# A four-layer conditional residual stack: other sums and another order of work in the last two tiles

## What was changed

Layer 3 of tile 30 sums in psZ and layer 2 of tile 31 in psY (everywhere else as before). TensorE's first half of layer 3 of tile 30 waits for x3 of tile 30 to have been read out of psZ, and layer 2 of tile 31 waits for x2 of tile 31 to have been read out of psY. Both halves of tile 30's low rank rows now stand behind the transposes of x3; the first half stood ahead of layer 2. ScalarE copies the high part of x3T of tile 31 and VectorE the low part; ScalarE copied both. The last layer 3 waits for x3 of tile 31, no longer for tile 30's output.

```diff
+        def sums_of(layer, u):
+            if isinstance(u, int) and (layer, u) in ((2, NT - 1), (3, NT - 2)):
+                return psY if layer == 2 else psZ
+            return psZ if layer == 2 else psY
...
             def copy_high_transposed(n, u):
-                act.wait_ge(xT_done[n], 3 if is_last(u) else u + 1)
+                act.wait_ge(xT_done[n], (3 if n == 1 else 2) if is_last(u) else u + 1)
                 nc.scalar.copy(xT_of(n, u)[:, HI], psT[:, HI]).then_inc(xT_ready[n], 8)
...
             high_part(2, NT - 1)
-            copy_transposed(2, NT - 1)
+            copy_high_transposed(2, NT - 1)
...
             split_low(2, last)
+            copy_low_transposed(2, last)
             make_out(last - 1)
...
             layer1(last_t)
             projection3(last_t - 1)
 
-            pe.wait_ge(x_ready[1], last_t + 1)
-            product(xT[2], w3, 0, range(K))
+            pe.wait_ge(x_ready[2], last_t)
+            product(xT[2], w3, 0, range(K), psZ)
             transposes(1, last_t)
             gated_transposes(last_t - 1)
-            low_rank3(last_t - 1, 0)
+
+            pe.wait_ge(x_ready[1], last_t + 1)
             layer2(last_t, variant, False)
-            product(xT[2], w3, 1, range(K))
+            product(xT[2], w3, 1, range(K), psZ)
             transposes(2, last_t)
-            low_rank3(last_t - 1, 1)
+            for n in range(HALVES):
+                low_rank3(last_t - 1, n)
             projection3(last_t, False)
 
-            pe.wait_ge(out_ready, last_t)
+            pe.wait_ge(x_ready[2], last_t + 1)
             product(xT_of(2, last_t), w3, 0, range(K))
```

More of the change, by code:

```diff
@@ L967, in add_x3 @@
                     dve.wait_ge(stored, u * 32)
-                nc.vector.scalar_tensor_tensor(out=x3_of(u), in0=psZ[:, :], scalar=unscale_of(1, u), in1=rows_of(1, u),
+                nc.vector.scalar_tensor_tensor(out=x3_of(u), in0=sums_of(2, u)[:, :], scalar=unscale_of(1, u), in1=rows_of(1, u),
                                                op0=ALU.mult, op1=ALU.add).then_inc(x_ready[2], 1)
@@ L973, in make_out @@
                 dve.wait_ge(unscale_ready[2], u + 1)
-                nc.vector.scalar_tensor_tensor(out=x3_of(u), in0=psY[:, :], scalar=unscale_of(2, u), in1=x3_of(u),
+                nc.vector.scalar_tensor_tensor(out=x3_of(u), in0=sums_of(3, u)[:, :], scalar=unscale_of(2, u), in1=x3_of(u),
                                                op0=ALU.mult, op1=ALU.add).then_inc(out_ready, 1)
@@ L1211, in copy_low_transposed @@
             def copy_low_transposed(n, u):
-                dve.wait_ge(xT_done[n], 3 if is_last(u) else u + 1)
+                dve.wait_ge(xT_done[n], (3 if n == 1 else 2) if is_last(u) else u + 1)
                 nc.vector.tensor_copy(xT_of(n, u)[:, LO], psT[:, LO]).then_inc(xT_ready[n], 8)
@@ L1381, in label_projection, with product @@
                 last.then_inc(la1_done, 1)
-            def product(xt, w, n, blocks):
+            def product(xt, w, n, blocks, sums=psY):
                 for k in blocks:
                     for i, (xp, wp) in enumerate(PASSES):
-                        nc.tensor.matmul(psY[:, n * BANK:n * BANK + BANK], xt[:, xp, k, :],
+                        nc.tensor.matmul(sums[:, n * BANK:n * BANK + BANK], xt[:, xp, k, :],
                                          w[:, wp, k * D + n * BANK:k * D + n * BANK + BANK],
@@ L1397, in _, with low_rank @@
             LOW_FIRST, LOW_SECOND = range(6), range(6, K)
-            def low_rank(n, terms, done, half_done=None):
+            def low_rank(n, terms, done, half_done=None, sums=psY):
                 for i, (lhsT, b) in enumerate(terms):
-                    last = nc.tensor.matmul(psY[:, n * BANK:n * BANK + BANK], lhsT, b[:, n * BANK:n * BANK + BANK],
+                    last = nc.tensor.matmul(sums[:, n * BANK:n * BANK + BANK], lhsT, b[:, n * BANK:n * BANK + BANK],
                                             start=False, stop=(i == len(terms) - 1))
@@ L1487, in low_rank3 @@
                 pe.wait_ge(hgT_copied, v + 1)
-                low_rank(n, [(hgT[:, xp, :], b3[:, wp, :]) for xp, wp in PASSES], l3_done, half_done)
+                low_rank(n, [(hgT[:, xp, :], b3[:, wp, :]) for xp, wp in PASSES], l3_done, half_done, sums_of(3, v))
             def layer3(v, first):
@@ L1538, in layer2_half @@
             def layer2_half(t, variant, n, adapter_next):
+                sums = sums_of(2, t)
                 for v in range(4):
@@ L1554, in layer2_half @@
                                 if v < 2:
-                                    last = nc.tensor.matmul(psZ[:, cols], xT[1][:, xp, k, :], weights2(v, wp, k, n),
+                                    last = nc.tensor.matmul(sums[:, cols], xT[1][:, xp, k, :], weights2(v, wp, k, n),
                                                             start=start, stop=stop)
@@ L1561, in layer2_half @@
                                         rows = slice(h * C, h * C + C)
-                                        last = nc.tensor.matmul(psZ[rows, cols], xT[1][:, xp, k, rows],
+                                        last = nc.tensor.matmul(sums[rows, cols], xT[1][:, xp, k, rows],
                                                                 weights2(slot, wp, k, n), start=start, stop=stop)
```

## The program it belongs to

```python
x = x + einsum('bct,bcd->bdt', x, L0_weights[id15])                 # mixes the 64 rows of a batch
x = x + x @ W1.T + 0.5 * (x @ lora_A[id2]) @ lora_B.T               # low rank, adapter by label
x = x + x @ L2_weight[id15].T                                       # 1024 x 1024 weights by batch
logits = x @ Wr.T + 5 * one_hot(id7)
gates = top-2 softmax of logits over 8 experts
x = x + x @ W3.T + 2 * einsum('bter,bte,eor->bto', x @ A, gates, B) # low rank, gated by expert
```

## Baseline

| | |
|---|---|
| median of 3 runs | 1282.51 us (1280.18, 1282.51, 1283.04) |
| profiled execution's own time | 1282.15 us |
| its span in the trace | 1280.0 us |
| TensorE (PE) busy | 1214.3 us, 95% |
| VectorE (DVE) busy | 683.1 us, 53% |
| ScalarE (ACT) busy | 542.3 us, 42% |
| granted TensorE clock, whole span | 0.993 of full speed |
| share of PE in the chain that ended last | 82% |

### Profiler output for the unedited kernel

How to read it: one execution, slowest core, us unless ns; L and a number is a source line. 1 busy time by engine, 2 the same in 40 slices (tenths; PEclk the granted TensorE clock), 3 DMA queues, 4 the chain that set the end, 5 groups by cost and what they waited for, 6 DMA issues and landing times.

```text
span 1280.0 us, 22919 instructions
## 1 busy us (share of the span) xinstructions
PE 1214.3 (95%) x6743; PEld 586.1 (46%) x6744; DVE 683.1 (53%) x1672; ACT 542.3 (42%) x621; POOL 41.7 (3%) x71
## 2 busy tenths in 40 slices
PE   2978799999999999999998999999999999999998
PEld 1433344444444544444444444444444444444443
DVE  5856376344647435664764647435547446355462
ACT  4864355125344216534555344126253225262441
POOL 0100000000000000000000000000000000000000
PEclk9989899999999999999999999999999999999999
DMA  7601664437363346636556353346363364463611
GB/s 256 261 1 31 185 184 99 83 67 205 67 189 82 67 88 193 198 70 193 164 122 192 66 183 81 72 107 181 70 197 67 67 185 96 83 198 80 185 32 34
DMA packets 212070, 159.31 MB, mean 124 GB/s; under 512 B 193904, under 2 KB 194032, under 8 KB 202832
## 3 DMA queue, kind: packets, MB, share of 16 engines
q1 hardware_dynamic: 203408, 96.12, 33.7%
q10 hardware_dynamic: 8640, 62.92, 12.8%
HBM read 95.57 MB, written 16.78 MB: 88 GB/s over the span
## 4 chain that ended last, share of the span: by engine, by line
PE 82%; DMA 4%; DVE 4%; ACT 3%; issue 3%; ACTq 3%; SPq 1%; DVEq 1%
PE psY L1387 43%; PE psZ L1556 21%; PE psY L1402 4%; PE psZ L1327 3%; PE psZ L1562 3%; PE psS L1370 3%; DMA x2T<-parts 3%; PE psZ L1570 2%; PE psS L1378 1%; DVE w L870 1%; ACTq L593 1%; ACT w L495 1%; DVE parts L939 1%; ACT parts L532 1%; ACT w L488 1%
## 5 line engine op out<-in xcount | busy, mean ns | idle before, releaser
L1387 PE MATMUL psY<-w,x3T 128*128 128x512 f16 x1536 | 342.1, 380 | 6.8 <-DVE w L870 3.8
L1387 PE MATMUL psY<-w,x1T 128*128 128x512 f16 x1536 | 339.4, 379 | 1.9 <-DVE w L870 1.2
L1556 PE MATMUL psZ<-w,x2T 128*128 128x512 f16 x1248 | 278.6, 379 | 4.6 <-DMA x2T<-parts 4.6
L1387 PEld LDWEIGHTS psY<-w,x3T 128*128 128x128 f16 x1536 | 147.7, 98 | 193.9 <-issue 15.6
L1387 PEld LDWEIGHTS psY<-w,x1T 128*128 128x128 f16 x1536 | 146.7, 98 | 171.4 <-issue 2.1
L1556 PEld LDWEIGHTS psZ<-w,x2T 128*128 128x128 f16 x1248 | 119.5, 98 | 147.3 <-issue 6.7
L939 DVE SCALAR_TENSOR_TENSOR parts<-xs,scale,parts 128x1024 f16<-128x1024 f32 x93 | 119.4, 1284 | 101.7 <-ACT parts L532 101.7
L870 DVE SCALAR_TENSOR_TENSOR w<-raw,wscale,w 128x2048 f32 (+1 forms) x64 | 147.9, 2351 | 42.7 <-ACT w L488 42.7
L488 ACT ACTIVATE w<-raw,wscale 128x2048 f32 (+1 forms) x64 | 124.7, 1995 | 62.1 <-DVE wscale L774 52.4
L532 ACT ACTIVATE parts<-xs,scale 128x1024 f16<-128x1024 f32 x93 | 106.8, 1148 | 60.6 <-DVE scale L906 50.5
L539 ACT ACTIVATE x3T<-xs 128x1024 bf16<-128x1024 f32 x30 | 31.7, 1057 | 225.0 <-DVE xs L968 225.0
(11 more groups left out here) (206 smaller groups left out, 812.2 us busy)
## 6 DMA issues: line engine op xcount, KB each, us to landing
raw<-in_W ACTq DMA_DIRECT2D x60, 1024.0 KB, 8.4
xs<-in_x SPq DMA_DIRECT2D x62, 256.0 KB, 3.5
out<-xs SPq DMA_DIRECT2D x60, 256.0 KB, 2.9
w<-in_W SPq DMA_DIRECT2D x8, 1024.0 KB, 7.7
raw<-in_W SPq DMA_DIRECT2D x4, 1024.0 KB, 11.1
w<-in_W SPq DMA_DIRECT2D x62, 16.0 KB, 2.1
w<-in_A SPq DMA_DIRECT2D x1, 640.0 KB, 4.8
w<-in_A SPq DMA_DIRECT2D x1, 544.0 KB, 5.8
```

The costliest lines, as they stand in the source:

```text
L1387: nc.tensor.matmul(psY[:, n * BANK:n * BANK + BANK], xt[:, xp, k, :], w[:, wp, k * D + n * BANK:k * D + n * BANK + BANK], start=(k == 0 an ...
L1556: last = nc.tensor.matmul(psZ[:, cols], xT[1][:, xp, k, :], weights2(v, wp, k, n), start=start, stop=stop)
```

## Expected

It took TensorE as the bound at the kernel's end, with short waits in the last 50 us. Gains of 1.55 (first 0.96 included) and 0.8 us sum to 2.35 us, giving 1279.9 us, range 1278.5 to 1281.4.

## Measured

Change in run time: -0.18%.

Over 20 runs each, the changed kernel takes 1280.08 us (1278.41 to 1282.53) and the kernel before 1282.47 us (1280.18 to 1283.74). The ratio is 0.9982, 95% interval 0.9976 to 0.9989: 0.18% faster, 2.39 us by the medians, clear of chance and just inside 0.2%.

What follows compares the result with a forecast made beforehand.

Steps and rivals of the forecast that it cites:

- First gap: Layer 3 of tile 30, first half: its 1.19 us wait for VectorE's read of psY goes; x2's transposes gain about 0.96 us.
- Second gap: Ahead of tile 31's layer 2: only x2T's copy is needed, not hgT's; start about 1.55 us earlier, first 0.96 included.
- Third gap: Tile 31's projection waits 1.37 us for ScalarE's second x3T copy; VectorE's copy and three more low rank rows gain 0.8 us.
- an upside where the branch ahead of layer 2 is hidden: Some unsized gain beyond the 2.35 us sum, where the branch into layer 2's variant, allowed 0.4 us, is hidden.
- The way to a slower kernel: Untouched loop changes pace: 0.2 us more in each of 29 passes, 5.8 us, about 1286 us; chance of slower 0.04.

Runs made afterwards that it cites:

- the second profile: The changed kernel timed and profiled again with no edit: 1280.31 us against 1282.88 us before, ratio 0.9978.
- the seven traces: Profiles of the kernel before, the changed kernel twice, it with matmuls filling layer 2's wait, and each of three parts alone; last stretch 42.60 to 44.92 us.

## Looking back

### Why the prediction was nearly right

The main cause of the measured gain is that three waits of TensorE in the last 50 us became shorter: ahead of layer 3 of tile 30, of layer 2 of tile 31 and of tile 31's projection. At full clock the stretch from tile 31's low rank rows to the last add takes 42.61 us in the changed kernel and 44.92 before, 2.31 us less, and the medians of the runs differ by 2.39 us (1282.47 to 1280.08). The prediction's sum was 2.35 us. Its terms came close, but that the predicted time is only 0.2 us off is partly luck, since the interval of the measured ratio is a gain of 1.4 to 3.1 us. Point by point:

- **First gap, held.** It said that layer 3 of tile 30, with its sums in psZ, starts with no wait, but that x2's transposes gain only 0.96 us because they then wait for x2's low part. They gained 0.98 us. With the places of the sums changed alone, they started 0.11 us after that part had landed.
- **Second gap, the step that was mis-sized.** It gave layer 2 about 0.4 us between the end of x2T's copy and its first matmul, so a start 1.55 us earlier in all. The start moved by 1.38 us (from 11.55 to 10.17 us into the stretch), since 0.59 us lie there (in the second profile the copy ends at 1242.58 and layer 2 starts at 1243.17). Before, a matmul that waited for hgT with no branch behind the wait started 0.05 us after the copy. What takes the 0.59 us is not shown. Behind the wait for the copy stand layer 2's other waits and the branch into one of four variants. In the kernel before they ran beside the low rank rows, and only 0.27 us without weight loads were seen there; now nothing covers them. Part of the miss came back: layer 2 itself took 10.53 instead of 10.61 us, so 1.46 us were gained by its end.
- **Third gap, held.** Ahead of tile 31's projection it gave 0.8 us for VectorE's copy beside ScalarE's, of a wait of 1.37 us and with three more low rank rows in it. From x3's transposes to the projection it took 3.07 us before, 2.22 with VectorE's copy alone and in the changed kernel, a gain of 0.85. The three more low rank rows took 0.65 us (1.46 less 0.81) and cost nothing: what limits the gain is ScalarE's remaining copy of 1.01 us, behind which the projection starts.
- **Not foreseen: the low clock.** In one of two profiles of the changed kernel the granted clock was 0.51 in the first 3.5 us of layer 2, and layer 2 took 12.21 us, 1.68 us more. Had this been the rule, the gain would be 0.63 us. The runs speak against it: 1280.31 us against 1282.88 in a second set is a gain of 2.57 us, with an interval of 1.8 to 4.0 us, and the same low clock came in the middle of the loop, which no edit touched, in four of the seven traces. With the wait ahead of layer 2 filled by matmuls the time was 1279.88 us, not to be told from the unfilled kernel's.
- **The chances leaned the wrong way.** The sum of 2.35 us lies under 0.2% (2.57 us), yet the prediction put 0.52 on more than that and only 0.44 on the class that came. Beside the sum it named an upside where the branch ahead of layer 2 is hidden, and the median of three runs of before, 1282.51 us, near the top of them. Neither added to the gain: the branch was not hidden (0.59 us instead of the 0.4 allowed), and twenty runs gave 1282.47 us. The border is close all the same: the second set of runs, at 0.22%, lies beyond it.
- **The way to a slower kernel,** 0.2 us more in each pass of the untouched loop, did not come: a loss of 5.8 us would have made the kernel slower than before, and it is 2.39 us faster.

### What to carry to other kernels

When a wait is removed, look for the next wait close behind it: of the 1.35 us by which a product started earlier here only 0.98 reached the transposes after it, as another engine's result came next. Work that nothing needs yet (here three low rank rows, 0.65 us) cost nothing when it was moved into a wait that stayed, and with that move alone the last stretch was 0.54 us shorter, as the rows had stood between a wait and the next stage. To judge a change of 2 us in a kernel whose runs scatter by 4 us, measure in the traces from an instruction shortly ahead of the change to the end, and look at the granted clock there; the spans of two single profiles said 0.1 us slower here.

### What was not expected of the hardware

The granted clock of TensorE can differ between two executions of the same code: after the same 1.58 us of idle time, with transposes ahead of it, it was 0.51 for 3.5 us in one profile and 1.00 in the other. In the idle time itself it was 1.00 in both. In the low stretch the weight loads of layer 2 come 0.43 us apart (PEld of the first profile of after):

```profile
1243.31 0.15 PEld L1564 LDWEIGHTS psY<-w,x2T 128*128 128x128 f16 x1 [0.28 <-issue]
1243.74 0.15 PEld L1564 LDWEIGHTS psY<-w,x2T 128*128 128x128 f16 x1 [0.28 <-issue]
1244.16 0.15 PEld L1564 LDWEIGHTS psY<-w,x2T 128*128 128x128 f16 x1 [0.28 <-issue]
```

At full clock, in the second profile of after, 48 such matmuls lie between the start of layer 2 (1243.17) and that of the next product (1253.54), 0.216 us each. The Trainium skill, "TensorE: Matmul & The Clock Gate", section "Wait — 56ns, not 53.3ns?", gives 426.7 ns from start to start for back-to-back matmuls of 512 columns at the lower level and 215.7 ns at the full one, and these traces agree.

The low level belongs neither to the new order nor to the last tiles. Between 680 and 712 us, in the loop that no edit touched, TensorE stands still twice, for 1.8 to 2.1 us and for 2.8 us. There the granted clock was 1.00 in three of the seven traces (before, the first profile of after, the sums alone), 0.95 in two (the filled kernel, the low rank rows alone) and 0.89 in two (the second profile of after, the copy alone). Right behind the first of these waits 30 matmuls of layer 2 took 5.11 us in the second profile of after and 3.43 us in the first. So an idle wait can come with the low level, and most often did not: ahead of layer 2 of tile 31 one of three profiles with an unfilled wait of 1.5 to 1.6 us shows it. What decides it stays open.

When two engines read different halves of the transposed tile in PSUM at the same time, ScalarE kept its pace: 1.01 us beside VectorE's copy of 0.69 us, and 1.01 us in the run with the low rank rows moved alone, where VectorE did nothing meanwhile. VectorE's copy was not timed alone; where it ran beside ScalarE's for half of its length only, it took 0.68 us. The Trainium skill, "PSUM — Partial Sum Buffer", section "Specifications (TRN2)", says that both engines can access PSUM in parallel at full bandwidth as long as they do not collide in one bank, a piece of 2 KiB in each partition. The high and the low half of psT, 1024 float16 numbers each, are of that size and lie apart, and the trace of ScalarE agrees.

The part ahead of the change scatters more than the change gains: in the seven traces tile 31's low rank rows start between 1229.46 and 1233.00 us, with the same work ahead of them, and the lowest belongs to the changed kernel with the fill, the highest to the same without it.
